# Attention's first chunk in another order: scores first, phases from PSUM, rounding per harmonic on VectorE, cosine in halves

**Profile.** The page is one execution under the profiler, slowest core; times in us unless marked ns, Lnnn a source line. Parts: engine busy times, 40 slices in busy tenths (PEclk is TensorE's granted clock), DMA queues, the critical chain, the costliest instruction groups (busy, mean ns, idle before and its releaser), DMA issues.

```text
span 307.8 us, 5295 instructions
## 1 busy us (share of the span) xinstructions
PE 247.1 (80%) x1347; PEld 162.3 (53%) x1348; DVE 209.8 (68%) x608; ACT 129.7 (42%) x200; POOL 142.2 (46%) x159
## 2 busy tenths in 40 slices
PE   4955897988864998799947976998979987988840
PEld 1423897877761543343414333347524877977840
DVE  4687474755667756898999979978582674665640
ACT  1500342333332679969794392532201432433300
POOL 8466578777760024565305005000014578777750
PEclk9999797999996999999985996799959997999995
DMA  7998212221004000000000002001221212121000
GB/s 198 309 335 304 60 50 70 66 62 50 23 16 137 0 0 0 0 2 0 0 0 0 0 1 71 0 14 56 66 70 35 56 56 69 59 63 47 20 13 0
DMA packets 18674, 18.33 MB, mean 60 GB/s; under 512 B 4020, under 2 KB 16574, under 8 KB 18400
## 3 DMA queue, kind: packets, MB, share of 16 engines
q1 hardware_dynamic: 14976, 11.80, 12.1%
q0 software_dynamic: 3680, 6.31, 7.1%
HBM read 13.64 MB, written 7.21 MB: 68 GB/s over the span
## 4 chain that ended last, share of the span: by engine, by line
PE 34%; DVE 19%; issue 16%; DMA 10%; POOL 8%; ACT 8%; DVEq 1%; POOLq 0%; ACTq 0%
DMA rows<-pairs,tok_i 8%; PE p_b L710 6%; POOL rows L434 4%; PE p_a L788 3%; PE p_y L796 3%; POOL x_rows L440 3%; PE p_b L788 2%; POOL out_x L440 2%; PE p_x L914 2%; PE p_d L923 2%; PE p_m L874 2%; PE p_b L841 2%; DVE vb L1207 2%; DVE num L1234 2%; DVE num L1239 2%
## 5 line engine op out<-in xcount | busy, mean ns | idle before, releaser
L434 POOL DMA_INDIRECT rows<-pairs,tok_i x46 | 48.6, 1056 | 19.6 <-issue 11.9
L1111 DVE TENSOR_SCALAR hT<-p_a,b_sb 128x128 f32<-128x128 f32 x96 | 27.0, 345 | 32.8 <-PE p_a L788 32.8
L710 PE MATMUL p_b<-ones_b 128*128 128x512 bf16 x131 | 37.1, 448 | 10.0 <-DMA xr<-x_rows 6.1
L569 ACT COPY w_now<-w_sb 128x512 f32 x46 | 28.4, 618 | 28.1 <-issue 19.6
L472 POOL TENSOR_TENSOR imb<-res,w_now 128x2048 f32<-128x2048 f32 x4 | 18.1, 4529 | 46.8 <-DVE cs L1226 46.8
L1111 DVE TENSOR_SCALAR hT<-p_b,b_sb 128x128 f32<-128x128 f32 x88 | 24.8, 345 | 18.6 <-PE p_b L788 18.2
L710 PEld LDWEIGHTS p_b<-ones_b 128*128 128x128 bf16 x131 | 14.4, 114 | 29.1 <-issue 13.4
L440 POOL DMA_INDIRECT x_rows<-res,tok_i x23 | 23.4, 1018 | 10.7 <-issue 5.8
L788 PE MATMUL p_a<-xsT,w_now 128*128 128x128 f32 x192 | 28.3, 294 | 0.0
L796 PE MATMUL p_y<-w_sb,hT 128*128 x192 | 27.0, 287 | 1.4 <-DVE hT L1111 1.4
L440 POOL DMA_INDIRECT out_x<-res,tok_i x23 | 23.2, 1010 | 10.2 <-issue 5.8
(11 more groups left out here) (233 smaller groups left out, 442.6 us busy)
## 6 DMA issues: line engine op xcount, KB each, us to landing
w_sb<-in_w SPq DMA_DIRECT2D x2, 2048.0 KB, 9.0
pairs<-xn SPq DMA_DIRECT2D x8, 256.0 KB, 3.9
pairs<-xr SPq DMA_DIRECT2D x8, 256.0 KB, 4.5
xr<-in_x SPq DMA_DIRECT2D x4, 256.0 KB, 3.6
xr<-x_rows SPq DMA_DIRECT2D x4, 256.0 KB, 3.7
rows<-pairs,tok_i POOLq DMA_INDIRECT x46, 2.7
cw_sb<-in_conv_w SPq DMA_DIRECT2D x1, 512.0 KB, 4.2
b_sb<-in_b SPq DMA_DIRECT2D x1, 512.0 KB, 8.3
```

What stands on the lines that cost most here:

```text
L434: g_.indirect_dma_start(out=rows[:, b % RING, :, :].rearrange("p i d -> p (i d)"), out_offset=None, in_=pairs[:, :], in_offset=bass.Indire ...
L569: nc.scalar.copy(w1_now[:, r % 2, :], w1_sb[:, bass.ds(e, 1), :].rearrange("p a h -> p (a h)")).then_inc(w1_ready, 1)
L710: mm(p_b[:, :], ones_b[:, :], ones, start=True, stop=True)
L1111: last = ts(hT[:, r % 2, P * j:P * (j + 1)], p_h[r % 2][:, P * j:P * (j + 1)], b1_sb[:, bass.ds(e, 1), j], 0.0, ALU.add, ALU.max)
```

**Timings so far.**

| what | us |
|---|---|
| median of 3 runs | 307.77 |
| the profiled execution's own time | 309.58 |
| its span | 307.8 |
| TensorE busy | 247.1 (80%) |
| VectorE busy | 209.8 (68%) |
| GpSimd busy | 142.2 (46%) |
| ScalarE busy | 129.7 (42%) |
| shares of the chain that ended last | PE 34%, DVE 19%, issue 16%, DMA 10%, POOL 8%, ACT 8% |

**Task.**

```python
z = x @ in_proj_w                       # D values, D gates, K scores
z = conv_general_dilated(pad(z), conv_w, ...) + conv_b   # 4 taps, depthwise, causal
x_val, x_gate, s_raw = z[..., :D], silu(z[..., D:2*D]), z[..., -K:]
p_w = exp(clip(score_scale * s_raw, -20, 20)) * time_weight
phi = x_val[..., None] * theta          # M = 4 harmonics
poly = w[0] + w[1]*x_val - w[2]*x_val**2
num_re, num_im, den = cumsum over tokens of (p_w*poly*cos(phi), p_w*poly*sin(phi), p_w)
re, im = num_re / max(den, 1e-4), num_im / max(den, 1e-4)
rs = rsqrt(mean of re**2 + im**2 over a head + 1e-5)
y = (re*rs*norm_re) @ W_re + (im*rs*norm_im) @ W_im
out = (y * x_gate) @ out_proj_w
```

**Modification.** For the first chunk alone: the scores are projected ahead of the values. The phases are read from PSUM with the bias folded in (`thb_sb`, made on GpSimd), two harmonics before and two after the Exp of the scores. Rounding and folding are done on VectorE for one harmonic at a time. Abs and the cosine's Sin run on two harmonics at a time, ahead of the sine, and each half is multiplied and scanned on its own. TensorE's order of projections, ScalarE's place of the first gates and VectorE's place of the denominator's scan change with it. The other chunks' arithmetic is as before, with wait counts renumbered.

```diff
+            g_.tensor_scalar(thb_sb[:, :], th_sb[:, :], cbv_sb[:, 0:1], 0.0, ALU.mult, ALU.add).then_inc(th_ready, 1)
...
+            def first_phases(m0):
+                act.wait_ge(zv_done, 1)
+                act.wait_ge(th_ready, 2)
+                for m in range(m0, m0 + 2):
+                    nc.scalar.activation(ub[:, m, :], p_a[:, :], ACT.Identity, scale=th_sb[:, m:m + 1],
+                                         bias=thb_sb[:, m:m + 1]).then_inc(ua_ready, 1)
+            def first_cosine(m0):
+                half = cs[:, 0, m0:m0 + 2, :]
+                act.wait_ge(r_ready, m0 + 2)
+                nc.scalar.activation(half, vb[:, m0:m0 + 2, :], ACT.Abs).then_inc(abs_ready, 1)
+                act.wait_ge(abs_ready, m0 // 2 + 1)
+                nc.scalar.activation(half, half, ACT.Sin, scale=-TWO_PI, bias=half_pi[:, :]).then_inc(cos_ready, 1)
+            def first_sine():
+                act.wait_ge(r_ready, M)
+                nc.scalar.activation(sn[:, :, :], vb[:, :, :], ACT.Sin, scale=-TWO_PI).then_inc(sin_ready, 1)
...
             nc.scalar.activation(spare[:, :], ones_b[:, 0:1], ACT.Exp)
+            score_copy()
             values(0)
-            score_copy()
-            phases(0)
-            round_phase(0)
+            first_phases(0)
             score_exp()
+            first_phases(2)
+            first_cosine(0)
+            first_cosine(2)
+            first_sine()
             values(1)
-            gates(0)
-            trig(0)
             phases(1)
             round_phase(1)
+            gates(0)
             den_squares()
             values(2)
             gates(1)
...
             def project_values(c):
+                if c == 1:
+                    pe.wait_ge(ua_ready, M)
...
-            xT_wait(NG)
-            project_values(0)
             xT_wait(NG + 1)
             xT_wait(2 * NG - 1)
             scores()
-            project_values(1)
+            project_values(0)
             project_gates(0)
             weights(0)
+            project_values(1)
+            weights(1)
+            group_sums()
+            project_gates(1)
             project_values(2)
-            group_sums()
-            weights(1)
-            project_gates(1)
-            project_values(3)
             for c in range(NG - 1):
                 heads(c)
+                if c == 0:
+                    project_values(3)
...
+            def first_reduce(m):
+                dve.wait_ge(ua_ready, m + 1)
+                steps.then(ts(vb[:, m, :], ub[:, m, :], ROUND, ROUND, ALU.add, ALU.subtract))
+                tt(vb[:, m, :], vb[:, m, :], ub[:, m, :], ALU.subtract).then_inc(r_ready, 1)
+            def first_real(m0):
+                half = cs[:, 0, m0:m0 + 2, :]
+                dve.wait_ge(cos_ready, m0 // 2 + 1)
+                dve.wait_ge(g_ready, 1)
+                tt(half, half, over(g_sb, 2), ALU.mult).then_inc(re_ready, 1)
+                dve.wait_ge(re_ready, m0 // 2 + 1)
+                for m in range(m0, m0 + 2):
+                    v.tensor_tensor_scan(num[:, m, :], cs[:, 0, m, :], unread[:, :], carry[:, m, :], ALU.add, ALU.bypass).then_inc(re_sums, 1)
...
             score_weights()
-            reduce_phase(0)
+            first_reduce(0)
+            first_reduce(1)
             time_weights()
+            first_reduce(2)
+            first_reduce(3)
             envelope(0)
+            first_real(0)
+            first_real(2)
             den_sums()
-            real(0)
             for c in range(NG):
-                real_sums(c)
+                if c:
+                    real_sums(c)
```

More of the change, by code:

```diff
@@ L106, in build @@
         th_sb = sb("th_sb", [P, M])
+        thb_sb = sb("thb_sb", [P, M])
         sp_sb = sb("sp_sb", [P, CK + 3])
@@ L419, in _ @@
             g_.tensor_scalar(th_sb[:, :], th_sb[:, :], float(1 / (2 * np.pi)), 0.0, ALU.mult, ALU.add).then_inc(th_ready, 1)
+            pool.wait_ge(th_ready, 1)
+            g_.tensor_scalar(thb_sb[:, :], th_sb[:, :], cbv_sb[:, 0:1], 0.0, ALU.mult, ALU.add).then_inc(th_ready, 1)
             g_.tensor_tensor(wri_sb[:, :, :, :], wri_sb[:, :, :, :],
@@ L468, in imag @@
                 pool.wait_ge(sin_ready, c + 1)
-                pool.wait_ge(re_ready, c + 1)
+                pool.wait_ge(re_ready, c + 2)
                 if c >= 1:
@@ L609, in phases @@
                 act.wait_ge(val_ready, c + 1)
-                if c >= 1:
-                    act.wait_ge(r_ready, c)
+                act.wait_ge(r_ready, M + c - 1)
                 act.wait_ge(th_ready, 1)
@@ L614, in phases @@
                     nc.scalar.activation(ub[:, m, :], val[:, c % 2, :], ACT.Identity, scale=th_sb[:, m:m + 1]).then_inc(ua_ready, 1)
+            def first_phases(m0):
[13 more added lines that the diff above has]
+                nc.scalar.activation(sn[:, :, :], vb[:, :, :], ACT.Sin, scale=-TWO_PI).then_inc(sin_ready, 1)
             def round_phase(c):
                 act.wait_ge(ua_ready, sum(ACT_M[:c + 1]))
-                if c >= 1:
-                    act.wait_ge(sin_ready, c)
+                act.wait_ge(sin_ready, c)
                 nc.scalar.activation(vb[:, :, :], ub[:, :, :], ACT.Identity, bias=round_c[:, :]).then_inc(v_ready, 1)
             def trig(c):
-                act.wait_ge(r_ready, c + 1)
+                act.wait_ge(r_ready, M + c)
                 if c >= 2:
@@ L626, in trig @@
                 nc.scalar.activation(cs[:, c % 2, :, :], vb[:, :, :], ACT.Abs).then_inc(abs_ready, 1)
-                if c >= 1:
-                    act.wait_ge(im_ready, c)
+                act.wait_ge(im_ready, c)
                 nc.scalar.activation(sn[:, :, :], vb[:, :, :], ACT.Sin, scale=-TWO_PI).then_inc(sin_ready, 1)
-                act.wait_ge(abs_ready, c + 1)
+                act.wait_ge(abs_ready, c + 2)
                 nc.scalar.activation(cs[:, c % 2, :, :], cs[:, c % 2, :, :], ACT.Sin, scale=-TWO_PI, bias=half_pi[:, :]).then_inc(cos_ready, 1)
@@ L638, in squares @@
                 if c == NG - 1:
-                    act.wait_ge(r_ready, NG)
+                    act.wait_ge(r_ready, M + NG - 1)
                     act.wait_ge(sin_ready, NG)
@@ L1204, in reduce_phase @@
             def reduce_phase(c):
-                dve.wait_ge(v_ready, c + 1)
+                dve.wait_ge(v_ready, c)
                 stt(vb[:, :, :], vb[:, :, :], ROUND, ub[:, :, :], ALU.subtract, ALU.subtract).then_inc(r_ready, 1)
+            def first_reduce(m):
[10 more added lines that the diff above has]
+                    v.tensor_tensor_scan(num[:, m, :], cs[:, 0, m, :], unread[:, :], carry[:, m, :], ALU.add, ALU.bypass).then_inc(re_sums, 1)
             def envelope(c):
@@ L1223, in real @@
             def real(c):
-                dve.wait_ge(cos_ready, c + 1)
+                dve.wait_ge(cos_ready, c + 2)
                 dve.wait_ge(g_ready, c + 1)
@@ L1228, in real_sums @@
             def real_sums(c):
[L1229 to L1232, removed]
+                dve.wait_ge(re_ready, c + 2)
+                dve.wait_ge(sq_ready, 2 * c)
+                dve.wait_ge(w_done, c)
                 for m in range(M):
```

**Predicted.** The new order was taken to make TensorE the limit ahead of the second chunk's Abs. Terms 3.4 (later Abs) + 2 (clock) - 1.9 (given back) + 0.6 (table load) made about 4 us later: 311.8 us, range 308 to 316.

**After the run.** Run time went up by 3.0%.

| | before | after |
|---|---|---|
| median, us | 308.3 | 317.85 |
| ratio, 95% interval | | 1.0295 (1.0252 to 1.0339) |
| the profiled execution's own time, us | 309.58 | 316.25 |
| its span, us | 307.8 | 314.5 |
| TensorE busy, us | 247.1 | 245.9 |

The profiled pair differs by 6.7 us, less than the medians, because the profiled execution of after is the fastest of its runs and that of before lies above its median. One of the four runs of before took 590.76 us; the ratio compares the fast runs alone.

What follows compares the result with a forecast made beforehand.

Steps and rivals of the forecast that it cites:

- The direction: Whole kernel: about 4 us later; chances 0.25 slower by over 2%, 0.71 within 2%, 0.04 faster by over 2%.
- the path: Attention stretch: TensorE's second gate and third value projections, 3.7 us each, then ScalarE's copy, delay the second chunk's Abs.
- the table load: ScalarE: a second load, if Sin and Silu now need one each, would cost 1.3 us; half counted, 0.6 us.
- the time given back: TensorE near 160: heads that run later fill an idle stretch, and about 1.9 us come back.
- I estimate both at about 128: Attention stretch: first gate activation, behind the second chunk's rounding, and running denominator, behind both cosine halves, ready at about 128.
- The gate's term: ScalarE: first gate activation follows the second chunk's rounding, at about 128; a possible second table load counted at half of 1.3 us.
- The clock's term: TensorE before the second gate projection: some 5.5 us idle lowers the clock, adding about 2 us.
- The 1.9 us given back near 160: TensorE near 160: heads that run later fill an idle stretch, returning about 1.9 us.
- The expected gain of 2.5 us on the first imaginary sums: First chunk: no ScalarE rounding pass and more overlap bring these sums about 2.5 us earlier, without reaching the end.
- 3.4: Second chunk's Abs on ScalarE: starts near 137.2 instead of 133.83, 3.4 us later, with the 9.3 us following unchanged.

**Why the prediction was wrong in size.**

The prediction was 311.8 us with a range up to 316; the measured time is 317.85, ratio 1.0295. The direction and the path were right; the time at which the path starts was put 3.7 us too early, and two smaller terms, the table load and the time given back, were mis-sized.

- **The path was right.** The prediction said that TensorE would become the limit because the second gate projection and the third value projection now come behind the denominator's scan and the first gate, and ScalarE's copy of that projection stands ahead of the second chunk's trigonometry. The trace shows this chain, and no loss is added behind it in this stage: the second chunk's Abs starts 8.37 us later (142.20 against 133.83), and the second cosine scans 8.36 us later.

- **The main cause**: the denominator's scan and the first gate activation, for both of which TensorE's queue waits, come too late. It is shown by undoing it: with the denominator's scan put back ahead of the cosine halves and the first gate activation ahead of the cosines, and all else of the change kept, the kernel takes 308.62 us against 308.86 before, ratio 1.0006. Either alone returns little: the scan moved alone gives 316.15 us, the gate alone 316.77 us, both against 309.39 before. They are two waits side by side on TensorE's queue, ending at 131.8 (scan) and 130.4 (gate) in the changed kernel.

- **The step that failed: "I estimate both at about 128"**, the time at which the running denominator and the first gate are ready. The estimate fits the scan's old length of 1.22 us: the scan began at 126.58, and would have ended at 127.8. But it began 0.45 us behind GpSimd's 4.50 us sine product, and took 5.14 us; the small group sum on TensorE behind it began at 131.77. The scan's two inputs both lay in SBUF. With the unused second one read from PSUM and the gate early, the scan took 1.20 us beside the same product and the kernel 313.1 us, near the 311.8 that were predicted. The Trainium skill's page "SBUF — State Buffer", section "Who interferes with whom", says that a VectorE instruction with two SBUF inputs contends with a GpSimd instruction that reads SBUF; the 5.14 and 1.20 us agree with it.

- **The gate's term was put in the wrong place.** The gate too was later than the 128 of the estimate: the rounding ahead of it ended at 128.44, a second table load on ScalarE (1.28 us, at 128.46) followed, and the gate ended at 130.44. But this is not added to the sum: TensorE waited until 131.8 for the scan anyway. The half of 1.3 us that was counted for the load should have been nothing, as long as the scan is later.

- **The clock's term was near, in part by luck.** About 2 us were expected for an idle time of 5.5 us; TensorE was idle 7.86 us, the clock stood at 0.55 from 132 to 136, and the gate projection took 5.35 us instead of 3.70. The size does not follow the idle time alone: with the scan moved alone the same projection took 6.43 us after 7.96 us of idle time, and with the gate early and the scan's unused input in PSUM 6.34 us after 5.52.

- **The 1.9 us given back near 160 were not.** The prediction let the heads, which run later, fill TensorE's idle time near 160 (near 169 in the kernel after). They cut its first gap from 3.91 to 2.35 us, but a second one of 2.39 us (2.02 before) stayed, the clock fell to 0.50 all the same, and the third gate projection took 4.95 us against 5.57 before. By the end of the attention part 7.2 of the 8.4 us were still there (last residual add at 221.12 against 213.92).

- **The expected gain of 2.5 us on the first imaginary sums did not appear.** GpSimd began its product 0.8 us earlier (126.13 against 126.93), and VectorE then sat in the denominator's scan; the sums began at 135.00, later than the 133.71 of before. With scan and gate moved back, the denominator's finishing step met the same product and took 4.85 us instead of 0.49, and TensorE ended the third value projection only at 133.00, where it had ended by 123.4 before; Abs started no earlier than before. What the rest of the change would bring without these two was not measured.

With the second gate projection started at 132.22 and not at 128.5 (3.7 us, of which the scan's extra length of 3.9 us is the cause), the clock's term and the time given back set to what they measured, and the table load at nothing, the sum is 3.4 + 3.7 + 1.7 - 1.2 = 7.6 us, worked out from the profiled pair, which differs by 6.7 us. The first three make 8.8 us where Abs moved by 8.4, and of the 7.2 us at the end of the attention part 0.5 more come back behind it. The medians differ by 9.5 us; the pair lies at the near ends of both spreads, and what sets those spreads was not settled.

**What to carry to other kernels.**

When a short operation feeds an engine with an ordered queue, its place in the order can matter more than its length: look up what else waits behind its consumer, and undo the waits together when two end at nearly the same time, since each alone hides the other. Before moving a VectorE operation, look at what GpSimd runs at its new place; an operand that is not needed can be read from PSUM. A reordering that brought VectorE's cosine scans forward by 6 us was worth nothing here, as it moved the one result that TensorE waited for to the end of the row.

**What the runs showed of the hardware.**

In two executions of one kernel, the change with the first gate put back ahead of the cosines, the engine that came second, of VectorE and GpSimd, was held. VectorE's scan of two SBUF inputs took 5.14 us when it began 0.44 us behind GpSimd's product and 2.06 us when it began 0.94 us ahead, with GpSimd's product stretched from 4.5 to 5.44 us; the kernel took 313.62 us in the one execution and 316.18 us in the other. A VectorE operation with one SBUF input and one scalar from PSUM was held as well: 4.85 us beside the product, 0.49 us alone; it had begun 0.03 us ahead of the product by the trace, while a smaller GpSimd product was ending. Held operations ended with GpSimd's product: the scan 1.07 to 1.09 us behind its end in three kernels, this one 0.27 to 0.28 us behind it in four.

With the first gate's Silu ahead of Sin one table load served both; with Sin first there were two, 1.28 us each, so that which function came first decided the number of loads here. The Trainium skill's page "ScalarE activation tables: per-element evaluation and per-set limits", section "What a function is on this engine", states that functions in one set need no switch and gives 1283 ns for a load; the traces here agree, with one load for Silu and Sin and 1.28 us for each.
